# First attention of an eight-core megakernel: norm on ScalarE, one exponential, denominators of two tiles at once, decay in PSUM; expert weights split later

**Trace summary.** How to read it: one execution, slowest core, us unless ns; L and a number is a source line. 1 busy time by engine, 2 the same in 40 slices (tenths; PEclk the granted TensorE clock), 3 DMA queues, 4 the chain that set the end, 5 groups by cost and what they waited for, 6 DMA issues and landing times.

```text
span 506.0 us, 9729 instructions; the slowest of 8 cores (498.3 to 506.0 us)
## 1 busy us (share of the span) xinstructions
PE 420.7 (83%) x3723; PEld 327.2 (65%) x3723; DVE 421.9 (83%) x984; ACT 231.8 (46%) x371; POOL 172.9 (34%) x187
## 2 busy tenths in 40 slices
PE   3878776764787797999999999999999998888771
PEld 1666555543676686777777777778777666665551
DVE  3699999988898963888798888888888678589997
ACT  2312222221133212566556565566655666476672
POOL 1234444432544400303024060604103233466563
PEclk9979999997799998699999999999999999899997
DMA  7911111144121308930000000000000000000000
GB/s 218 278 55 43 41 43 42 43 139 153 42 83 43 120 6 232 298 137 3 1 3 1 3 1 2 1 3 1 1 3 3 1 1 2 1 1 1 1 1 21
DMA packets 9981, 26.19 MB, mean 52 GB/s; under 512 B 816, under 2 KB 2352, under 8 KB 9680
## 3 DMA queue, kind: packets, MB, share of 16 engines
q1 hardware_dynamic: 9936, 25.57, 15.9%
HBM read 16.92 MB, written 8.65 MB: 51 GB/s over the span
## 4 chain that ended last, share of the span: by engine, by line
PE 49%; DVE 30%; issue 11%; POOL 4%; ACT 1%; DVEq 0%; POOLq 0%
PE ps L1269 12%; PE ps L1244 10%; PE ps L1284 9%; DVE xn L331 4%; DVE search_halves L1070 4%; DVE sa L770 3%; PE ps L1255 2%; DVE rec L773 2%; PE ps L1298 2%; DVE small L1083 2%; PE ps L1222 2%; PE ps L1167 2%; DVE small L1086 1%; PE ps L1329 1%; DVE probs L911 1%
## 5 line engine op out<-in xcount | busy, mean ns | idle before, releaser
L620 ACT ACTIVATE probs<-probs 128x768 f32<-128x768 f32 x128 | 108.0, 844 | 88.7 <-DVE probs L911 87.7
L911 DVE SCALAR_TENSOR_TENSOR probs<-ps,cst 128x768 f32<-128x768 f32 x128 | 117.6, 952 | 35.7 <-PE ps L1269 35.6
L320 POOL TENSOR_TENSOR rstd<-vareps,minus_half 128x4 f32<-128x4 f32 x24 | 24.4, 1018 | 189.7 <-DVE vareps L313 189.6
L1269 PE MATMUL ps<-qk 24*128 24x256 f32 (+1 forms) x1024 | 72.5, 360 | 1.4 <-DVE probs L911 1.4
L1269 PEld LDWEIGHTS ps<-qk 24*128 24x128 f32 x1024 | 58.6, 192 | 14.2 <-issue 9.7
L1284 PE MATMUL ps<-probs,vx 128*32 128x256 f32 (+1 forms) x1024 | 56.0, 338 | 0.4 <-ACT ot L694 0.4
L503 POOL TENSOR_TENSOR hl<-h,hh 128x512 fp32r<-128x512 f32 x32 | 41.0, 1284 | 27.3 <-ACT hh L637 26.9
L331 DVE TENSOR_SCALAR xn<-x,moments,rstd 128x128 f32<-128x128 f32 x72 | 44.7, 730 | 6.3 <-POOL rstd L320 6.3
L886 DVE TENSOR_TENSOR qk<-ps,cst 128x512 f32<-128x512 f32 x64 | 43.6, 683 | 4.3 <-PE ps L1244 4.2
L1244 PE MATMUL ps<-axh,wqkv_hi 128*128 128x256 f32 x128 | 42.4, 332 | 3.0 <-DVE axl L858 1.9
L1284 PEld LDWEIGHTS ps<-probs,vx 128*32 128x32 f32 x1024 | 27.3, 110 | 20.6 <-issue 2.5
(11 more groups left out here) (178 smaller groups left out, 933.3 us busy)
## 6 DMA issues: line engine op xcount, KB each, us to landing
expert_weights_split<-halves SPq DMA_DIRECT2D x16, 512.0 KB, 2.8
raw<-w_dram SPq DMA_DIRECT2D x2, 2048.0 KB, 11.3
w1h<-expert_weights_split SPq DMA_DIRECT2D x4, 512.0 KB, 13.6
w1l<-expert_weights_split SPq DMA_DIRECT2D x4, 512.0 KB, 16.0
w2h<-expert_weights_split SPq DMA_DIRECT2D x4, 512.0 KB, 15.5
w2l<-expert_weights_split SPq DMA_DIRECT2D x4, 512.0 KB, 17.9
cst<-consts_dram SPq DMA_DIRECT2D x1, 833.5 KB, 9.5
wts<-weights_in_dram SPq DMA_DIRECT2D x1, 576.0 KB, 7.2
```

Of the source, the lines that this page charges most:

```text
L320: pool.tensor_tensor(rstd[:, par, :], vareps[:, par, :], minus_half[:, :], ALU.pow).then_inc(norm.rstd, 1)
L620: act.activation(p, p, ACT.Exp, scale=12.0 ** -0.5).then_inc(a_p, 1)
L911: dve.scalar_tensor_tensor(probs[:, k % 4, 2 * pair:2 * pair + 2, :], ps[:, 2 + 2 * pair:4 + 2 * pair, 0:KEPT], -CLIP, limits, ALU.max, AL ...
L1269: mm = pe.matmul(ps[:, 2 + h, at:at + T - first_key], qk[rows, u, T + first_key:T + first_key + P], qk[rows, u, first_key:T], start=True, ...
```

**Timings so far.**

- median of 3 runs: 506.41 us (506.39 to 506.50)
- the profiled execution: 507.81 us
- span of its slowest core (core 1): 506.0 us
- spans of its cores: 498.3 to 506.0 us
- TensorE busy: 420.7 us (83%)
- VectorE busy: 421.9 us (83%)
- ScalarE busy: 231.8 us (46%)
- GpSimd busy: 172.9 us (34%)

**Computes.**

```python
x_prev = jnp.pad(x, ((0, 0), (1, 0), (0, 0)))[:, :-1]
k = (x * mix_k + x_prev * (1.0 - mix_k)) @ Wk.T
v = (x * mix_v + x_prev * (1.0 - mix_v)) @ Wv.T
r = jax.nn.sigmoid((x * mix_r + x_prev * (1.0 - mix_r)) @ Wr.T)
# one step of the scan over time, per head h of 8 channels; ew = exp(-exp(time_decay)), u = time_first
eu = jnp.exp(u + kt)
num = sa + eu * vt
den = sb + jnp.maximum(eu.sum(-1, keepdims=True), 1e-06)
ek = jnp.exp(kt)
new_sa = ew * sa + ek * vt
new_sb = ew * sb + ek.sum(-1, keepdims=True)
out = num / den
# ...
return r * wkv @ Wo.T

# layers
x = x + _L0_attn_ref(_layernorm(x), ...)
x = x + _L0_ffn_ref(_layernorm(x), ...)
x = x + _L1_attn_ref(_layernorm(x), ...)
x = x + _L1_ffn_ref(_layernorm(x), ...)
```

**Change tried.**

- The first two norms become one sequence of 16: VectorE makes the statistics (two tiles at every second step) and minus the mean, GpSimd the power and the product `shift`, and ScalarE applies scale and shift.
- `exp(first + k)` is gone. The head sums of it come from `ek` with weights scaled by `exp(first)`, in the same matmul as the plain sums; `first_kv` is made from `kv` on ScalarE.
- The denominators of two tiles lie in 64 rows, so one scan, one maximum and one reciprocal serve two tiles; gating and output lie two tiles behind (`LAG`).
- GpSimd multiplies the numerators by `1 + tanh`, so that VectorE's gating is one multiplication. The decay, which the scan of the numerators reads, lies in PSUM.
- The experts' weights are loaded after the second layer and split by GpSimd in the second attention, straight into their place; the way through DRAM is gone. The constants come in two transfers.

The diff, cut to its core; most removed lines stand in the listing above:

```diff
+        def norm12_stats(dve, n):
...
+            moments_of(dve, norm12, n, slot, blocks(n % NT))
+            dve.tensor_scalar(minus_mean[:, slot, :], moments[:, slot, :, 0], -1.0, None, ALU.mult).then_inc(norm12.centre, 1)
+        def norm12_rstd(pool, n):
+            slot = n % RING
+            pool.wait_ge(norm12.chain, (n + 1) * CH)
+            if n >= RING:
+                pool.wait_ge(norm12.ready, (n - RING + 1) * TB)
+            pool.tensor_tensor(rstd[:, slot, :], vareps[:, slot, :], minus_half[:, :], ALU.pow).then_inc(norm12.rstd, 1)
+            pool.wait_ge(norm12.rstd, n + 1)
+            pool.wait_ge(norm12.centre, n + 1)
+            pool.tensor_tensor(shift[:, slot, :], minus_mean[:, slot, :], rstd[:, slot, :], ALU.mult).then_inc(norm12.shift, 1)
+        def norm12_apply(act, n):
+            slot = n % RING
+            act.wait_ge(norm12.shift, n + 1)
+            if n >= 2:
+                act.wait_ge(norm12.turned, n - 1)
+            xt = blocks(n % NT)
+            for j in range(TB):
+                act.activation(xn[:, n % 2, j, :], xt[:, j, :], ACT.Identity, bias=shift[:, slot, j:j + 1],
+                               scale=rstd[:, slot, j:j + 1]).then_inc(norm12.ready, 1)
...
             sp.dma_start(raw, w1_in).then_inc(raw_in[0], 16)
...
+            sp.wait_ge(w_low, PIECES)
+            sp.dma_start(raw, w2_in).then_inc(raw_in[1], 16)
...
-                src = raw[:, at_tile(n % PIECES, SPLIT)]
-                hi, lo = halves[:, n % 2, 0, :], halves[:, n % 2, 1, :]
+                at = at_tile(n % PIECES, SPLIT)
+                hi, lo = (w1h, w2h)[n // PIECES][:, at], (w1l, w2l)[n // PIECES][:, at]
                 pool.wait_ge(raw_in[n // PIECES], 16)
...
+                pool.tensor_copy(hi, raw[:, at]).then_inc(w_high, 1)
+                pool.wait_ge(w_high, n + 1)
+                pool.tensor_tensor(lo, raw[:, at], hi.bitcast(F32), ALU.subtract).then_inc(w_low, 1)
...
+                if s == 0:
+                    norm12_rstd(pool, 1)
+                    norm12_rstd(pool, 2)
+                elif s % 2 and s < NT:
+                    norm12_rstd(pool, s + 2)
+                    norm12_rstd(pool, s + 3)
                 if live(s + 1):
                     turned_low(s + 1, 1 - par)
+                if live(s):
+                    numerators(s, par)
+            def numerators(t, par):
+                pool.wait_ge(c_sa, t * 2 + 2)
+                pool.wait_ge(act2, t * 2 + 2)
+                if t >= 1:
+                    pool.wait_ge(c_open, t)
+                pool.tensor_tensor(num, first_kv[:, par, :, :], sa[:, par, :, 0:T], ALU.add).then_inc(c_num, 1)
+                pool.wait_ge(c_num, t + 1)
+                if t >= RING:
+                    pool.wait_ge(c_gated, t - RING + 1)
+                pool.tensor_tensor(opened[:, t % RING, :], th1[:, par, :], num.rearrange("p b t -> p (b t)"), ALU.mult).then_inc(c_open, 1)
...
                     if u == (2 if s else 3) and live(s + 1):
-                        norm_rstd(pool, norms[2], s + 1, 1 - par)
+                        norm3_rstd(pool, s + 1, 1 - par)
                     if u == 3 and 1 <= s < NT - 1:
-                        norm_apply(pool, norms[2], s + 1, 1 - par)
+                        norm3_apply(pool, s + 1, 1 - par)
+                    if s >= 1 and u % 2:
+                        split(4 * (s - 1) + u // 2)
...
+                norm12_apply(act, s + 1)
                 if s >= 2:
-                    act.wait_ge(c_gated, s - 1)
+                    act.wait_ge(c_kv, s - 1)
+                    act.wait_ge(sums_done, s - 1)
                 act.wait_ge(proj_done, s * 3 + 1)
                 act.activation(ek[:, par, :], ps[:, 1, :], ACT.Exp).then_inc(act1, 1)
-                act.activation(eu[:, par, :], ps[:, 1, :], ACT.Exp, bias=vec[:, V_FIRST:V_FIRST + 1]).then_inc(act1, 1)
-                act.wait_ge(proj_done, s * 3 + 3)
-                act.activation(th[:, par, :], ps[:, 3, :], ACT.Tanh, scale=0.5).then_inc(act1, 1)
                 if s == NT - 1:
                     gated_high_part(0, 0)
                 else:
                     copy_xT(s + 1, 1 - par)
+                act.wait_ge(proj_done, s * 3 + 3)
+                if s >= 1:
+                    act.wait_ge(act2, s * 2 - 1)
+                act.activation(th, ps[:, 3, :], ACT.Tanh, scale=0.5).then_inc(act1, 1)
+                act.wait_ge(act1, s * 2 + 2)
+                if s >= 2:
+                    act.wait_ge(c_open, s - 1)
+                act.activation(th1[:, par, :], th, ACT.Identity, bias=1.0).then_inc(act2, 1)
+                act.wait_ge(c_kv, s + 1)
+                act.activation(first_kv[:, par, :, :], kv[:, par, :, :], ACT.Copy, scale=ew[:, 2:3]).then_inc(act2, 1)
...
+            def times_v(t, par):
+                dve.wait_ge(proj_done, t * 3 + 2)
+                dve.wait_ge(act1, t * 2 + 1)
+                if t >= 2:
+                    dve.wait_ge(act2, t * 2 - 2)
+                dve.tensor_tensor(kv[:, par, :, :].rearrange("p b t -> p (b t)"), ps[:, 2, :], ek[:, par, :], ALU.mult).then_inc(c_kv, 1)
             def decayed_sums(t, par):
...
+                if t == 0:
+                    dve.wait_ge(setup, 6)
+                    dve.wait_ge(decay_ready, 1)
+                if t >= 2:
+                    dve.wait_ge(c_num, t - 1)
+                dve.wait_ge(c_kv, t + 1)
                 for b in range(SEQS):
-                    dve.tensor_tensor_scan(sa[:, b, 1:T + 1], decay, kv[:, b * T:(b + 1) * T], 0.0,
+                    dve.tensor_tensor_scan(sa[:, par, b, 1:T + 1], ps[:, 7, 0:T], kv[:, par, b, :], 0.0,
                                            ALU.mult, ALU.add).then_inc(c_sa, 1)
-                dve.wait_ge(c_den, t * 3 + 2)
+            def reciprocals(p):
+                dve.wait_ge(sums_done, 2 * p + 2)
+                dve.tensor_tensor_scan(sden[:, 1:T + 1], hdecay[0:PAIR_ROWS, :], ps[0:PAIR_ROWS, 4, 0:T], 0.0, ALU.mult, ALU.add).then_inc(c_den, 1)
+                dve.wait_ge(c_den, p * 3 + 1)
+                dve.scalar_tensor_tensor(den, ps[PAIR_ROWS:2 * PAIR_ROWS, 4, 0:T], 1e-6, sden[:, 0:T], ALU.max, ALU.add).then_inc(c_den, 1)
+                dve.wait_ge(c_den, p * 3 + 2)
+                if p >= 1:
+                    dve.wait_ge(c_spread, 2 * p)
                 dve.reciprocal(rec, den).then_inc(c_den, 1)
             def gate_sums(t, par):
-                dve.wait_ge(c_num, t + 1)
+                dve.wait_ge(c_open, t + 1)
                 dve.wait_ge(c_spread, t + 1)
-                dve.tensor_tensor(wkv, ps[:, 5, :], num, ALU.mult).then_inc(c_wkv, 1)
-                dve.wait_ge(c_wkv, t + 1)
-                dve.wait_ge(act1, t * 3 + 3)
                 if t >= 2:
                     dve.wait_ge(o_done, t - 1)
-                dve.scalar_tensor_tensor(gated[:, par, :], th[:, par, :], 1.0, wkv, ALU.add, ALU.mult).then_inc(c_gated, 1)
+                dve.tensor_tensor(gated[:, par, :], ps[:, 5, :], opened[:, t % RING, :], ALU.mult).then_inc(c_gated, 1)
...
-                handover = s in (NT - 1, NT)
+                if s % 2 == 0 and LAG <= s <= NT:
+                    reciprocals(s // 2 - 1)
                 if s == NT:
                     gated_low_part(0, 0)
...
+                if live(s - LAG - 1):
+                    residual(s - LAG - 1, o_done, 0.5, resid1, wo_bank(s - LAG - 1))
+                if s == 0:
+                    norm12_stats(dve, 1)
+                    norm12_stats(dve, 2)
+                elif s % 2 and s < NT:
+                    norm12_stats(dve, s + 2)
+                    norm12_stats(dve, s + 3)
+                if live(s):
+                    times_v(s, par)
+                if live(s - LAG):
+                    gate_sums(s - LAG, par)
                 if s == 0:
                     later_weights()
+                if live(s):
+                    decayed_sums(s, par)
...
+                dve.wait_ge(comb_copied, 1)
+                dve.tensor_scalar(ps[:, 7, 0:T], one, ew[:, 3:4], None, ALU.mult).then_inc(decay_ready, 1)
...
+            def spread(t):
+                p, parity = t // 2, t % 2
+                pe.wait_ge(c_den, p * 3 + 3)
+                if t == 0:
+                    pe.wait_ge(comb_copied, 3)
+                else:
+                    pe.wait_ge(c_gated, t)
+                for b in range(SEQS):
+                    at = C_SPREAD + (parity * SEQS + b) * P
+                    mm = pe.matmul(ps[:, 5, b * T:(b + 1) * T], cst[0:PAIR_ROWS, at:at + P], rec, start=True, stop=True)
+                mm.then_inc(c_spread, 1)
+            def head_sums(t, par):
+                pe.wait_ge(act1, t * 2 + 1)
+                parity = t % 2
+                if t == 0:
+                    pe.wait_ge(sums_ready, 1)
+                if parity == 0 and t >= 2:
+                    pe.wait_ge(c_den, 3 * (t // 2 - 1) + 2)
+                for b in range(SEQS):
+                    i = parity * SEQS + b
```

(126 more changed lines are left out.)

245 lines of the change are left out of this document (84 added, 161 removed).

**Predicted.** VectorE was taken to bound the first attention, then TensorE at 7.9 us a tile. First attention 28 us won, about 3 returned, 1 or 2 won; feed-forward 7 won; second attention 0 to 1 lost: -33, 473 us, range 464 to 486.

**After the run.** New time over old: 0.930, so faster.

| | before | after |
|---|---|---|
| time, us | 506.46 (506.39 to 507.54) | 471.3 (471.23 and 471.32) |
| ratio, with its 95% interval | | 0.930 (0.928 to 0.932) |
| the profiled execution, us | 507.81 | 471.32 |
| span of its slowest core, us | 506.0 (core 1) | 469.4 (core 3) |
| last residual of the first attention, us | 122.9 | 94.8 |

Slower executions, in which several cores showed a lower TensorE clock, are left out everywhere; of the changed kernel they are two, with 496.7 and 499.7 us. The kernel is 35 us faster; 473 us were forecast, in a range of 464 to 486. The stages of the slowest cores give 28.1 us in the first attention (122.9 - 94.8), 7.0 in the feed-forward (69.4 against 62.4) and -1.1 in the second attention (its transposes span 193.8 us before, 194.9 after).

The account below looks back on a forecast made before the run.

Parts of the forecast that it names:

- Main cause: First attention: VectorE sets the 11.9 us tile; its work falls to 6 to 6.5, TensorE next, 7.9 us a tile.
- the terms of the prediction for it: First attention: seven periods 4.0 us shorter give 28; lag and early statistics return about 3; the start wins 1 or 2.
- The single terms for VectorE: First attention, per tile: norm's apply 2.7 us, half of 1.72 reciprocal, scan and maximum 0.5, two products 0.6 each, shorter scans.
- the weights' move: First attention: GpSimd without splits helps shorten numerator scans; shorter first load and no stores beside it win 1 or 2 us.
- The decay in PSUM: First attention: with GpSimd free of splits, it may bring each numerator scan from 1.07 us to some 0.7.
- Scale and shift on ScalarE: First attention: VectorE loses the four pieces of the norm's apply, 4 x 0.68 = 2.7 us a tile.
- The feed-forward: Feed-forward: without the apply on VectorE, a tile goes from about 7.5 us to 6.5 to 6.7; eight tiles give 7.
- The second attention: Second attention: TensorE's, GpSimd has room for 16 splits of 2 us; 0 to 1 us lost.
- The forecast way to a slower kernel: First attention: waits keep 12 us a tile; splits delay second attention's norm 1 us a tile; 512 us; slower at 0.04.

**Why the prediction was right, and where it missed.**

**Main cause, right.** The prediction held that VectorE sets the pace of the first attention, that the change brings its 11.9 us a tile down to 6 to 6.5 us of work, and that TensorE then holds the tile at 7.9. In the trace VectorE is busy 6.3 us a tile, TensorE has no gap, and the tile takes 7.68 us. The stage gave 28.1 us of the 35, where the terms of the prediction for it add up to 26.5 (28 for the periods, 3 given back, 1 to 2 won at the start). This is the main cause of the 35 us: VectorE's work for a tile of the first attention fell below TensorE's. The single terms for VectorE add up to 5.9 us and not to 6 or more. The rest to 6.3 has a part that no term named: the small step ahead of the norm's power (`vareps`) takes 0.49 us in the mean in place of 0.17.

**How it splits.** Moving the experts' weights alone, in the kernel before, gave 20 us (487.8 us); all the rest alone, in the changed kernel with the weights handled as before, gave 26 (481.7 us, ratio 0.948). Together they give 35, not 46: both take time off VectorE, and past TensorE's 7.68 us nothing more is won in the first attention. The prediction put the weights' move down as a shorter scan and 1 or 2 us at the start. That was too little: the stage gave 13.9 us by this alone, as GpSimd's splits held up the norm's apply as well (0.68 us a piece in the mean, 0.34 without them). With only this moved, VectorE was still full (62.86 of 65 us) at 10.3 us a tile; it took the shorter list to get from there to TensorE's 7.68. What the single exponential, the denominators of two tiles and the shorter gating are worth one by one was not measured, and the early loads and stores moved together with the splits.

**The decay in PSUM, right in direction and without weight.** It was to shorten a scan from 1.07 to some 0.7 us, together with the splits' absence. A scan takes 0.67 us in the changed kernel. The splits' absence has no part in that: with the weights moved alone the scans stayed at 1.07 us. With the decay alone put back into SBUF they took 0.79 us in the mean and the kernel 472.9 us, 1 to 2 us over the changed one and within the interval. So most of the way from 1.07 to 0.67 came with the new order of work, in which fewer scans stand beside a GpSimd instruction; that this order is the reason is read from the traces and not tested.

**Scale and shift on ScalarE, not needed for the total as the change orders it.** The prediction counted 2.7 us a tile for taking them off VectorE. Without the splits beside them the four pieces take 1.1. With them back on VectorE, two tiles ahead, the period was 8.03 us in place of 7.68 and the kernel 471.7 us, equal to the changed one: the first attention ended 5.2 us later and the feed-forward was 9.3 us shorter; one tile ahead, the period was 10.66 us and the kernel 492 us, from waits between VectorE and TensorE, with neither engine full. Where in the order the apply stands counted for 20 us. Which engine does it counted for nothing in the total, but only because ScalarE's feed-forward had a wait of its own, told next.

**The feed-forward, right in its sum, wrong in its mechanism.** The step that failed is the period: by taking the apply off VectorE it was to fall from 7.5 us to 6.5 or 6.7. It rose, to 7.62 (before, residuals at 153.46 and 160.97 us, 7.51 apart). The change put scale and shift of a later tile ahead of the silus in ScalarE's list, and they wait for statistics that stand behind VectorE's products, which wait for the silus. With the silus first the period was 5.87 us, under the forecast. What the stage did gain came with the splits' absence: in the kernel before with only the weights moved, the apply still on VectorE, the period was 6.14 us and the stage 60.4 us long, 9.0 less than before, where the whole change gave 7.0. In the changed kernel the 7.0 us lie in the stage's irregular steps, where the kernel before had one piece of the apply standing 4.93 us behind a split and GpSimd's memsets (3.54 with the weights moved), and eight pieces in a row that took 4.98 us near the end (2.13 with the weights moved): 3.4 us up to the first residual (16.3 us after the last of the first attention before, 12.9 after), and 3.6 from there to the last (53.1 against 49.5). That the sum came to the 7 us forecast is chance; over the medians of the cores it is 8.2.

**The second attention, sized too small.** 0 to 1 us lost was forecast for 16 splits. The transposes span 192.6 us on seven of the eight cores before and 194.9 to 195.0 on all eight after, which is 2.3 us more; only the slowest core of the kernel before, with 193.8, makes it 1.1. The forecast way to a slower kernel, a ring of waits at 12 us a tile in the first attention, didn't come in the change, but the run with the apply one tile ahead had one at 10.66.

**What to carry to other kernels.**

When an engine is full, add up its list for one period and that of the next engine: gains add until the second is reached, and what lies beyond it buys nothing. When an operation moves to another engine, check where in that engine's list it stands and what it waits for: an early place for a late input can close a ring of waits, in which no engine is full (here 10.66 us a tile against 8.03, and 7.62 against 5.87). Two changes that give the same total may have won and lost in different stages: compare stage by stage before calling one of them worthless. Where the mean of an instruction is above its shortest, ask the trace for both, and look at what GpSimd does in the long ones.

**What the runs showed of the hardware.**

A short gap in TensorE's work, in the hand-over to the feed-forward, cost more than itself on some cores. TensorE stood for 2.84 us, after 43 us without a gap, on both of the cores shown here. Granted clock from 78 to 100 us in the changed kernel, core 3, then core 1:

```profile
78.00:100.00 22.00, 16.90 (x53) 12.40 (x52) 11.00 (x22) 8.10 (x16) 2.44 (x2) 0.58 0.00 1
```

```profile
78.00:100.00 22.00, 16.51 (x87) 13.10 (x86) 11.89 (x26) 10.98 (x23) 3.66 (x4) 0.92 0.00 1
```

On core 3 the first matmuls behind the gap come 0.42 us apart where they came 0.23 apart before it, and from the first of them to the end of the first attention it takes 12.7 us. On core 1 they are still 0.23 apart, come 0.43 apart only from 85.2 to 87 us, and it takes 8.9 us. The granted clock goes between 2.4 and 1.2 GHz, and 0.58 is a mean of a stretch that lies mostly at the lower. The Trainium skill, "TensorE: Matmul & The Clock Gate", section "What's actually happening", describes these two states and that the engine's recent activity chooses between them; the trace agrees on the two states, and why the same gap was followed by the lower one at once on core 3 and not on core 1 stays open. All cores run the same program, and yet in the kernel with the silus first three cores with clock 1.00 in this stretch end the first attention at 88.5 to 89.0 us and have spans of 455.4 to 456.0, and two with 0.57 and 0.58 end it at 94.9 and 95.2 and have spans of 464.0 and 464.8. In the changed kernel, whose spans differ by 5 us, this isn't all: the core with the shortest span (464.4 us) had 0.61 here.

A reciprocal of 128 by 256 takes 1.72 us and one of 64 by 256 takes 1.75: for this instruction the number of rows costs nothing, and one reciprocal for two tiles halves the cost of a tile.
